# b2 added by a transposing product in the second layer's sum, in place of a repeated copy of all b2

## Chip, cores, metric

The kernel runs on one core of one Trainium2 chip. The metric is the device time of one execution in microseconds (us); the median of several runs counts.

## What is computed

The input x has 32 graphs of 256 nodes with 128 features, in fp32. A graph attention layer is added to x, and after it a mixture of experts:

```python
def _L0_ffn_ref(x, Wr, br, W1, b1, W2, b2):
    logits = xf @ Wr + br                       # 8192 tokens, 64 experts
    topk_logits, topk_idx = jax.lax.top_k(logits, TOP_K)      # TOP_K = 2
    gates = jax.nn.softmax(topk_logits, axis=1)
    ...
    for e in range(E):
        h = jax.nn.relu(xf @ W1[e] + b1[e])     # 128 -> 256
        y = h @ W2[e] + b2[e]                   # 256 -> 128
        out = out + combine[:, e:e + 1] * y
x = x + _L0_gnn_ref(_layernorm(x, axis=-1), adj, L0_gnn_W, L0_gnn_a)
x = x + _L0_ffn_ref(_layernorm(x, axis=-1), L0_ffn_Wr, L0_ffn_br, L0_ffn_W1, L0_ffn_b1, L0_ffn_W2, L0_ffn_b2)
```

So b2[e] is one row of 128 numbers that is added to the result of every token that expert e handles.

## The kernel before

All engines run their own program in one block; semaphores order them. There are three stages.

*Attention and routing.* A software pipeline over the 32 graphs. TensorE (PE), the vector engine (DVE) and ScalarE (ACT) compute attention, the second layer norm, the router's two best experts of each token and each token's place in its expert's region of a DRAM buffer. GpSimd (POOL) then scatters the rows of the graph's 256 tokens there, four indirect DMAs per graph (L449). The first 16 graphs go to early_rows, the others to late_rows. Meanwhile the sync engine (SP) loads x, the small weights, the experts' W1 and W2 in eight parts (L316, L321), the padding rows, and copies what is left over from the early regions to the late ones (L357).

*The plan.* When all tokens are placed, DVE and PE make a table of 192 tiles of 128 rows each: the expert of each tile (tile_e) and its first row (tile_r). PE runs products without use around it (`hold_clock`, L1125) to keep its clock up. SP waits for the last scatters (L383), for the table (L385) and for the copies (L386).

*Experts.* 192 tiles in 24 turns of eight (UN = 8); the first and the last turn are written out and the others are a loop. At the start of each turn every engine reads the turn's table words into registers (`words_of`, L258). For each tile SP loads 128 rows (L396 or L399), PE turns them (L1143), DVE copies them from PSUM (L924), computes the result rows' addresses (L927), copies the expert's two columns of b1 (L931) and its W1 (L932) from w1b to a small buffer; PE makes the hidden layer transposed (L1150, two products), ACT adds b1 and applies relu (L585), PE makes the second layer (L1168, two products summed in PSUM), DVE adds b2 on the way out of PSUM (L961), and POOL scatters the 128 result rows (L457). There are four row buffers and four result buffers (NB = 4), and DVE is three tiles ahead with the weights (AHEAD = 3). Before DVE overwrites a result buffer it waits for the landing of the scatter four tiles back (L959).

*The end.* SP loads the two results of each token back (L409); DVE and ACT weigh them with the gates and add them to x (L972, L978, L596), and SP stores.

How the biases get there: b1 comes as 64 rows of 256 (L333), is transposed by PE (`route_setup`, L1086) and copied by DVE behind each expert's W1 in w1b (L666), so that it lies in columns, one per half of the hidden layer. b2 lies in the tile b2b, 64 x 128 numbers on each of the 128 partitions, that is 4.1 MB. Before that the same memory serves as scratch of the first stage (`early`), so it is loaded in three parts (`load_b2`, L371), when the first stage has finished with each of them. SP issues them behind all of its copies, and DVE waits for them in front of the expert turns (L940).

The ring of b1 columns for the tiles (`bias`, L176) lies in tiles that the first stage used for other things.

## Time and profile before

| | us |
|---|---|
| median of 3 runs | 516.27 |
| lowest, highest | 516.05, 517.57 |
| the profiled execution | 518.14 |
| its span, first to last instruction | 516.2 |
| PE busy with matmuls | 398.2 |
| DVE busy | 394.6 |
| POOL busy | 318.0 |
| ACT busy | 290.0 |

The mean granted clock of PE is 0.914 of full speed. Times in rows are us from the start of the span unless marked ns. Busy times of pipelined instructions overlap, so a busy share does not say what bounds the kernel. A DMA in the chain of waits stands from the start of the instruction that issued it to its landing. Time named "issue" is time in which an engine waited for nothing that the profile shows.

### The profile page before, as it was taken

To read this page: it belongs to the slowest core of one execution; us is meant where nothing else is said; L and a number is where in the kernel's file an instruction comes from. 1 tells how busy PE (TensorE), PEld (TensorE's weight loads), DVE (VectorE), ACT (ScalarE), POOL (GpSimd) and SP (SyncE) were. 2 spreads that over 40 slices of the span, in tenths; PEclk is the share of its full clock that TensorE was granted. 3 is DMA by queue.
4 is the path that set the end of the run, shared out by engine and by line. 5 is a ranking of instruction groups with operands and counts; after the bars stand their busy time and mean duration, and the time that the engine had idled before them with its cause. 6 is when DMAs were issued, how large, how long until landed. Compare 5 with 4: busy or idle time off the path is not lost.

```text
span 516.2 us, 14263 instructions
## 1 busy us (share of the span) xinstructions
PE 398.2 (77%) x3226; PEld 357.8 (69%) x3227; DVE 394.6 (76%) x2084; ACT 290.0 (56%) x902; POOL 318.0 (62%) x345
## 2 busy tenths in 40 slices
PE   7779999998999857298888888888888788884000
PEld 5668888887999735197888778878878788773000
DVE  5799999998899974166877687768767687772595
ACT  3788888886899820044555445444535445442581
POOL 1007777776677777037777777777677777776000
PEclk9999999997999965779999999999989999997555
DMA  6899998795458585833333333333333333220999
GB/s 175 230 238 263 344 329 223 201 244 124 110 135 240 118 250 149 330 72 98 88 103 95 95 91 94 96 96 88 96 84 95 88 89 72 54 54 1 316 347 312
DMA packets 102870, 81.65 MB, mean 158 GB/s; under 512 B 11369, under 2 KB 95546, under 8 KB 102706
## 3 DMA queue, kind: packets, MB, share of 16 engines
q1 hardware_dynamic: 91906, 63.82, 48.3%
q0 software_dynamic: 10240, 17.09, 10.4%
q10 hardware_dynamic: 688, 0.33, 0.3%
q8 instruction: 14, 0.23, 0.2%
q14 instruction: 22, 0.18, 0.1%
HBM read 51.28 MB, written 38.40 MB: 174 GB/s over the span
## 4 chain that ended last, share of the span: by engine, by line
issue 25%; POOL 25%; DMA 18%; DVE 15%; DVEq 7%; PE 5%; ACT 2%; POOLq 1%; SPq 1%; ACTq 0%
DMA expert_results<-tok,dest 11%; POOL late_rows L449 11%; POOL early_rows L449 10%; DVEq L258 5%; POOL expert_results L457 4%; DVE x_all L972 3%; DVE tok L961 2%; DMA early_rows<-tok,dest 2%; DVE x_all L978 2%; DMA late_rows<-tok,dest 2%; DVE dest L927 1%; DMA w1b<-expert_results 1%; DVE wide L924 1%; DVE wide L932 1%; DMA a_sb<-L_gnn_a 1%
## 5 line engine op out<-in xcount | busy, mean ns | idle before, releaser
L457 POOL DMA_INDIRECT expert_results<-tok,dest x192 | 189.4, 987 | 78.6 <-issue 56.6
L1150 PE MATMUL bank<-wide 128*128 128x128 f32 x768 | 124.5, 286 | 27.2 <-DVE wide L932 26.6
L1150 PEld LDWEIGHTS bank<-wide 128*128 128x128 f32 x768 | 103.2, 195 | 35.9 <-DVE wide L932 35.7
L1168 PE MATMUL bank<-w,wide 128*128 x768 | 121.4, 281 | 5.0 <-issue 4.7
L1168 PEld LDWEIGHTS bank<-w,wide 128*128 128x128 f32 x768 | 102.2, 194 | 10.6 <-issue 10.5
L585 ACT ACTIVATE wide<-bank,rden 128x128 f32<-128x128 f32 x192 | 59.9, 363 | 81.5 <-PE bank L1150 80.1
L585 ACT ACTIVATE wide<-bank,negmax 128x128 f32<-128x128 f32 x192 | 60.0, 363 | 68.0 <-PE bank L1150 67.3
L449 POOL DMA_INDIRECT early_rows<-tok,dest x64 | 64.5, 1008 | 54.7 <-DVE dest L788 39.7
L961 DVE TENSOR_TENSOR tok<-bank,b2b 128x128 f32<-128x128 f32 x192 | 55.5, 289 | 31.8 <-DMA expert_results<-tok,dest 29.7
L449 POOL DMA_INDIRECT late_rows<-tok,dest x64 | 61.8, 966 | 23.9 <-issue 18.9
L924 DVE COPY wide<-bank 128x128 f32<-128x128 f32 x192 | 54.7, 285 | 19.5 <-PE bank L1143 14.9
L932 DVE COPY wide<-w1b 128x256 f32 x192 | 64.7, 337 | 0.3 <-issue 0.3
L1143 PE MATMUL bank<-ident,tok 128*128 128x128 f32 x192 | 53.9, 282 | 11.1 <-DMA tok<-early_rows 9.9
L927 DVE SCALAR_TENSOR_TENSOR dest<-tok,cole 128x1 uint32<-128x1 f32 x192 | 40.6, 211 | 28.0 <-issue 28.0
L1023 PE MATMUL bank<-b2b 128*128 128x130 f32 x256 | 36.7, 288 | 3.7 <-ACT b2b L517 3.7
L1143 PEld LDWEIGHTS bank<-ident,tok 128*128 128x128 f32 x192 | 28.0, 146 | 12.4 <-issue 10.1
L1005 PEld LDWEIGHTS bank<-ident,b2b 128*128 128x128 f32 x256 | 34.6, 196 | 1.4
L1023 PEld LDWEIGHTS bank<-b2b 128*128 128x128 f32 x256 | 32.0, 196 | 4.4 <-ACT b2b L517 4.4
L1005 PE MATMUL bank<-ident,b2b 128*128 128x128 f32 x256 | 34.5, 279 | 0.0
L523 ACT ACTIVATE b2b<-bank,rden 128x128 f32<-128x128 f32 x64 | 20.0, 364 | 18.8 <-DVE rden L696 17.6
L510 ACT ACTIVATE b2b<-b2b,negmax 128x256 f32<-128x256 f32 x64 | 29.3, 520 | 0.0
L596 ACT ACTIVATE w1b<-w1b,gate 128x128 f32<-128x128 f32 x64 | 19.6, 387 | 17.2 <-DMA w1b<-expert_results 17.2
(164 smaller groups left out, 714.5 us busy)
## 6 DMA issues: line engine op xcount, KB each, us to landing
tok<-late_rows SPq DMA_DIRECT2D x130, 66.0 KB
w1b<-L_ffn_W SPq DMA_DIRECT2D x8, 1024.0 KB, 9.7
w<-L_ffn_W SPq DMA_DIRECT2D x16, 512.0 KB
w1b<-expert_results SPq DMA_DIRECT2D x8, 1024.0 KB, 11.8
early_rows<-b2b SPq DMA_DIRECT2D x1, 4224.0 KB, 23.1
late_rows<-b2b SPq DMA_DIRECT2D x1, 4224.0 KB, 26.5
late_rows<-early_rows SPq DMA_DIRECT2D x64, 66.0 KB
out<-x_all SPq DMA_DIRECT2D x8, 512.0 KB, 6.3
```

Of the source, the lines that this page charges most:

```text
L449: pool.indirect_dma_start(out=xs_a if g < MID else xs_b, out_offset=bass.IndirectOffsetOnAxis(ap=dest[q][:, TOPK * i + k:TOPK * i + k + 1] ...
L457: pool.indirect_dma_start(out=ys, out_offset=bass.IndirectOffsetOnAxis(ap=ydest[k], axis=0), in_=yout[k % NB], in_offset=None, bounds_chec ...
L585: ins = nc.scalar.activation(hT[q][:, c, :], f_h[q][:, c, :], ACT.Relu, bias=bias[k % NB][:, c:c + 1])
L924: nc.vector.tensor_copy(xT[k % 2], f_xT[k % 2])
L927: nc.vector.scalar_tensor_tensor(out=ydest[k % UN], in0=xin[k % NB][:, D + 1:D + 2], scalar=cole[:, bass.ds(e, 1)], in1=xin[k % NB][:, D:D ...
L932: nc.vector.tensor_copy(wbuf[k % 2], w1b[:, bass.ds(e, 1), 0:HID]).then_inc(fed[k % NB], 1)
L961: nc.vector.tensor_tensor(yout[k % NB], f_y[k % NB], b2b[:, bass.ds(e[k] * D, D)], ALU.add).then_inc(y_done[k % NB], 1)
L1005: ins = mm(ps_z[:, i, j * P:(j + 1) * P], h[g % NH][:, j, 3 + D:4 + D].to_broadcast([P, P]), ident[:, :], **more)
L1023: ins = mm(ps_o[:, i, :], pT[g % 2][:, j, i * P:(i + 1) * P], h[g % NH][:, j, 0:HE], start=(j == 0), stop=(j == GT - 1))
L1143: nc.tensor.transpose(f_xT[k % 2], xin[k % NB][:, 0:D], ident[:, :]).then_inc(x_turned[k % NB], 1)
L1150: ins = mm(f_h[q][:, c, :], wbuf[q][:, c * P:(c + 1) * P], xT[q], start=True, stop=True)
L1168: ins = mm(f_y[k % NB], hT[k % 2][:, c, :], w2[:, bass.ds(e[k], 1), c, :], start=(c == 0), stop=(c == HC - 1))
```

## The change

b2 is loaded once, early, as 64 rows of 128 (32 KB), to a place in w2 that W2's last part overwrites later; SP waits for b1_done before it loads that part. PE transposes it with b1 (a third product in `route_setup`), and DVE copies three columns per expert in place of two into w1b, whose pitch grows from 258 to 259 numbers per expert. Each tile's bias buffer has three columns and memory of its own. The second layer's sum gets a third product: the stationary side is the b2 column repeated 128 times, the moving side is the identity, with the transposing flag, so that row b2 is added for each of 128 tokens. DVE's add becomes a copy. The three late loads of b2, the waits in front of them, and DVE's wait for them go. The scratch memory keeps its size under another name.

```diff
-WB = HID + HC
+WC = HC + 1
+WB = HID + WC
...
+        b2_sb = w2[0:NE, NE - 1, 0, :]
...
-        bias = [negmax[0], negmax[1], rden[0][:, 0, :], rden[1][:, 0, :]]
+        bias = [sb(f"bias{i}", [P, WC]) for i in range(NB)]
...
-        ps_b1 = bank[7][:, 0:HC * NE]
+        ps_b1 = bank[7][:, 0:WC * NE]
...
             sp.dma_start(b1_sb, b1).then_inc(b1_in, 16)
+            sp.dma_start(b2_sb, b2).then_inc(b1_in, 16)
             sp.wait_ge(adj_in, 16 * GT)
...
+                sp.wait_ge(b1_done, 1)
                 load_w1(q)
                 load_w2(q)
             copy_left(turn_of, NE // UN)
 
-            b2_flat = b2.rearrange("e d -> (e d)")
-
-            def load_b2(start, stop):
-                sp.dma_start(b2b[:, start:stop], b2_flat[start:stop].partition_broadcast(P)).then_inc(b2_in, 16)
-
-            sp.wait_ge(o_done, NG)
-            load_b2(0, b2_mid)
-            sp.wait_ge(lg_done, NG)
-            sp.wait_ge(x1_done, NG)
-            load_b2(b2_mid, b2_late)
-            sp.wait_ge(counted, 2)
-            sp.wait_ge(dest_done, NG)
-            sp.wait_ge(gate_sub, 1)
-            load_b2(b2_late, NE * D)
...
                 nc.vector.tensor_copy(w1b[:, :, HID:WB].rearrange("p e c -> p c e"),
-                                      ps_b1.rearrange("p (c e) -> p c e", c=HC)).then_inc(b1_done, 1)
+                                      ps_b1.rearrange("p (c e) -> p c e", c=WC)).then_inc(b1_done, 1)
...
-            dve.wait_ge(b2_in, 16 * 3)
...
-                    nc.vector.tensor_tensor(yout[k % NB], f_y[k % NB],
-                                            b2b[:, bass.ds(e[k] * D, D)], ALU.add).then_inc(y_done[k % NB], 1)
+                    nc.vector.tensor_copy(yout[k % NB], f_y[k % NB]).then_inc(y_done[k % NB], 1)
...
-                pe.wait_ge(b1_in, 16)
+                pe.wait_ge(b1_in, 16 * 2)
                 for c in range(HC):
-                    ins = nc.tensor.transpose(ps_b1[:, c * NE:(c + 1) * NE], b1_sb[:, c * P:(c + 1) * P],
-                                              ident[0:NE, 0:NE])
-                ins.then_inc(b1_ps, 1)
+                    nc.tensor.transpose(ps_b1[:, c * NE:(c + 1) * NE], b1_sb[:, c * P:(c + 1) * P],
+                                        ident[0:NE, 0:NE])
+                nc.tensor.transpose(ps_b1[:, HC * NE:WC * NE], b2_sb, ident[0:NE, 0:NE]).then_inc(b1_ps, 1)
...
                     for c in range(HC):
-                        ins = mm(f_y[k % NB], hT[k % 2][:, c, :], w2[:, bass.ds(e[k], 1), c, :],
-                                 start=(c == 0), stop=(c == HC - 1))
-                    ins.then_inc(y_ps[k % NB], 1)
+                        mm(f_y[k % NB], hT[k % 2][:, c, :], w2[:, bass.ds(e[k], 1), c, :],
+                           start=(c == 0), stop=False)
+                    mm(f_y[k % NB], bias[k % NB][:, HC:WC].to_broadcast([P, P]), ident[:, :],
+                       is_transpose=True, start=False, stop=True).then_inc(y_ps[k % NB], 1)
```

## Rows read from the trace of the kernel before

**Rows 1.** The page, the chain of waits, by engine and by line.
```profile
issue 25%; POOL 25%; DMA 18%; DVE 15%; DVEq 7%; PE 5%; ACT 2%; POOLq 1%; SPq 1%; ACTq 0%
DMA expert_results<-tok,dest 11%; POOL late_rows L449 11%; POOL early_rows L449 10%; DVEq L258 5%; POOL expert_results L457 4%; DVE x_all L972 3%; DVE tok L961 2%; DMA early_rows<-tok,dest 2%; DVE x_all L978 2%; DMA late_rows<-tok,dest 2%; DVE dest L927 1%; DMA w1b<-expert_results 1%; DVE wide L924 1%; DVE wide L932 1%; DMA a_sb<-L_gnn_a 1%
```

**Rows 2.** The page, groups: busy us, mean ns; idle before, with its releaser.
```profile
L457 POOL DMA_INDIRECT expert_results<-tok,dest x192 | 189.4, 987 | 78.6 <-issue 56.6
...
L961 DVE TENSOR_TENSOR tok<-bank,b2b 128x128 f32<-128x128 f32 x192 | 55.5, 289 | 31.8 <-DMA expert_results<-tok,dest 29.7
...
L924 DVE COPY wide<-bank 128x128 f32<-128x128 f32 x192 | 54.7, 285 | 19.5 <-PE bank L1143 14.9
...
L1143 PE MATMUL bank<-ident,tok 128*128 128x128 f32 x192 | 53.9, 282 | 11.1 <-DMA tok<-early_rows 9.9
...
L1005 PE MATMUL bank<-ident,b2b 128*128 128x128 f32 x256 | 34.5, 279 | 0.0
```

**Rows 3.** POOL's waits, 226 to 476 us: us in total, times, longest.
```profile
POOL expert_results L457 <- issue: 56.6, 180, 2.1
POOL expert_results L457 <- DVE tok L961: 22.0, 12, 17.8
```

**Rows 4.** Chain in order of time, 199 to 236: start, us, what.
```profile
206.75 8.17 DMA late_rows<-tok,dest
...
215.96 3.44 DMA tok<-early_rows
...
219.53 0.46 PE bank L1143
...
223.26 0.85 PE bank L1168 x4
...
227.41 0.20 POOL expert_results L457
```

**Rows 5.** DMAs that read or write tok, issued 214 to 245.
```profile
DMA to landing us min/median/max: 2.2/2.3/3.2
```

**Rows 6.** SP's line L371, the three loads of b2.
```profile
L371 SPq DMA_DIRECT2D b2b<-L_ffn_b x3: 358/363/418, 204.9 to 205.9; - x3
...
DMA to landing us min/median/max: 10.2/11.1/13.2
```

**Rows 7.** Stretches: us, PE, PEld, DVE, ACT, POOL busy, clock, DMA share, GB/s.
```profile
208.00:210.00 2.00, 1.67 (x16) 1.24 (x13) 0.09 (x1) 0.00 (x0) 0.00 (x0) 1.00 0.90 320
...
214.00:216.00 2.00, 0.00 (x0) 0.00 (x0) 0.00 (x0) 0.00 (x0) 0.00 (x0) 0.50 1.01 418
...
220.00:225.00 5.00, 4.43 (x21) 4.24 (x21) 2.96 (x17) 1.25 (x4) 0.00 (x0) 0.50 0.21 46
```

**Rows 8.** The chain, 0 to 45 us; last, the issue of b1's load.
```profile
11.97 0.28 PE bank L1086 x2
...
18.30 0.31 DVE w1b L666
...
b2b<-L_ffn_b SPq DMA_DIRECT2D x1, 64.0 KB, 4.4
```

**Rows 9.** Instructions by time, one turn: start, us, what, idle before.
```profile
338.54 0.29 DVE L961 TENSOR_TENSOR tok<-bank,b2b 128x128 f32<-128x128 f32 x1
...
338.64 0.71 PE L1150 MATMUL bank<-wide 128*128 128x128 f32 x4 [1.07 <-DVE wide L932]
...
340.05 1.03 POOL L457 DMA_INDIRECT expert_results<-tok,dest  x1 [0.30 <-issue]
340.08 0.14 PEld L1143 LDWEIGHTS bank<-ident,tok 128*128 128x128 f32 x1
...
341.08 0.14 PEld L1143 LDWEIGHTS bank<-ident,tok 128*128 128x128 f32 x1
...
345.69 0.27 PE L1143 MATMUL bank<-ident,tok 128*128 128x128 f32 x1
...
346.71 0.29 DVE L924 COPY wide<-bank 128x128 f32<-128x128 f32 x1
```

More of the change, by code:

```diff
@@ L71, in build @@
         w2 = sb("w2", [P, NE, HC, D])
-        b2b = sb("b2b", [P, NE * D])
+        scratch = sb("scratch", [P, NE * D])
         used = [0]
@@ L76, in early @@
             n = int(np.prod(shape)) * mybir.dt.size(dt) // 4
-            v = b2b[0:parts, used[0]:used[0] + n]
+            v = scratch[0:parts, used[0]:used[0] + n]
             used[0] += n
@@ L107, in build @@
         logv_h, y0_h, ysq_h, rstd_h = (early(HT) for _ in range(4))
-        b2_mid = used[0]
         elu = [early(GT, D) for _ in range(2)]
@@ L113, in build @@
         br_parts = [early(NE, dt=BF16, parts=1) for _ in range(3)]
-        b2_late = used[0]
         hot = [early(GT, TOPK, NE, dt=BF16) for _ in range(2)]
@@ L197, in build @@
         x_in = [sem(f"x_in{i}") for i in range(len(X_TILES) - 1)]
-        w_in, a_in, route_in, b1_in, adj_in, w1_in, w2_in, b2_in = (
-            sem(s) for s in ("w_in", "a_in", "route_in", "b1_in", "adj_in", "w1_in", "w2_in", "b2_in"))
+        w_in, a_in, route_in, b1_in, adj_in, w1_in, w2_in = (
+            sem(s) for s in ("w_in", "a_in", "route_in", "b1_in", "adj_in", "w1_in", "w2_in"))
         pads_out = sem("pads_out")
```

## Prediction

> **What bounds the kernel now.** I read the chain of waits first. Its lines name the scatters of the routing stage (L449), then the scatters of expert results (L457), and two DMA landings; the engines that compute are a small part [rows 1]. So the first question for every edit is whether it lies under GpSimd (POOL), which issues the scatters, or in a hole where POOL has nothing to issue.
>
> The groups by line give POOL's pace in the expert stage: 192 scatters of 987 ns [rows 2]. The list of POOL's own waits in that stage gives 56.6 us of "issue" in 180 pauses, 0.31 us each, and 22.0 us of waiting for the vector engine's L961, of which 17.8 is the single wait before the first tile [rows 3]. A tile therefore costs 0.99 + 0.31 = 1.30 us, and 192 of them 249 us. That is the whole expert stage, and TensorE (PE), the vector engine (DVE) and ScalarE run under it.
>
> The stretch between the stages is the hole. The last scatter of the routing stage is issued at 206.75 and takes 8.17 us to land; the sync engine (SP) waits for it (L383), then needs 1.05 us to read its first row numbers, and issues the first tile's load at 215.96. That lands after 3.44 us; PE starts at 219.53, at the low clock (a group of four products takes 0.85 us), and POOL's second result scatter stands at 227.41, from where the even pace begins [rows 4]. Neither landing is normal. Around the start of the expert stage a DMA that touches the same tiles (both the scatters and the loads, 66 KB) lands in 2.2 to 3.2 us, 2.3 in the middle [rows 5]. What is different before 219: SP issued the three parts of b2, repeated for 128 partitions, at 204.9 to 205.9, and they took 10.2 to 13.2 us to land [rows 6], so to about 219. In those us the DMA engines are busy 0.90 to 1.01 of the time at 320 to 418 GB/s while every compute engine is idle after 209.7 [rows 7].
>
> **The change part by part.**
>
> *The late load of b2 goes (4.1 MB).* The last routing scatter then lands without that company. I bound it by the same rows: 2.3 us (middle) to 3.2 us (longest) [rows 5], and take 2.7, since some copies issued by SP just before it are still on the way. Gain 8.17 - 2.7 = 5.5 us, bounds 5.0 and 5.9; no more than 8.17 can be had, and nothing if something else delays it (a rival below). The first tile's load falls from 3.44 to 2.3 us: gain 1.1, bounds 0 and 1.2. What is late next? DVE, which writes the tables that SP and PE wait for, has all but 0.09 us of its work behind it at 208, and PE's clock-holding products end at 209.7 [rows 7]; the scatter would land at 206.75 + 2.7 = 209.45, SP would issue at 210.5, and the load would land at 212.8. Nothing else is later than that, so the whole 6.6 us should come out of the hole. DVE's wait for b2 costs nothing today, as its first tile comes after the last part of b2 has landed.
>
> *The early load of b2 (32 KB), a third transposing product at L1087, a DVE copy of three columns in place of two at L666.* SP issues b2 behind b1, in time that it spends waiting for adj. b1's load is among SP's first and lands 4.4 us after its issue, and PE takes it at 11.97 [rows 8], some 4 us later; the second load, of half the size and issued right behind, is covered; without that cover PE would wait the difference. The two products of L1086 cost 0.28 us of the chain, so one more is 0.14; the copy of 128 elements is 0.31 us of the chain, and 64 more are about 0.07 by the 128-element copies at 282 to 290 ns and one element a cycle of the same engine [rows 2, 8]. Both stand on the chain of the first us, in front of POOL's first scatter, and everything behind shifts by it: +0.2 us, bounds 0 and 0.4. The new wait of SP for b1_done comes more than 150 us after that event: nothing.
>
> *Each tile's add of b2 (L961) becomes a copy.* 192 adds from PSUM take 289 ns in the mean, 192 copies from PSUM of the same shape (L924) 285 [rows 2]: 4 ns each, on an engine that POOL's pace covers. Nothing. The bias copy has one more element: nothing for the same reason, and its own tiles in place of borrowed ones change no wait.
>
> *Each tile gets a tenth pass on PE.* A plain fp32 product is two passes here: L1005's 128 products, 4 for each of 32 graphs, stand as 256 matmuls; a transposing one is a single pass, L1143's 192 products stand as 192 [rows 2]. A repeated column as the stationary side, which L1005 already has, loads like any other. A tile now has 4 + 1 + 4 = 9 passes in a step of 1.00 us (341.08 - 340.08) [rows 9], 0.11 each, so the new step is 1.11 us. The mean of 1.30 us hides that, but the work comes in turns of eight tiles, 10.33 us long by POOL, and once per turn DVE stops to read the turn's expert numbers into registers. I follow one turn [rows 9]. DVE's stop makes PE wait 1.07 us, to 338.64. From there PE runs six steps to the transposition at 345.69, which ends at 345.96, and DVE takes it at 346.71, since it first waits for a result buffer. PE's lead is 0.75 us. Six added passes take 0.67 of it; PE's own pauses for DVE inside the six steps can give back some tenths. The lead stays at 0.1 to 0.5 us. So POOL remains the bound: cost 0, bounds 0 and 0.2 us per turn. POOL has its own reserve too: the first tile of a turn is added at 338.54 to 338.83 and scattered at 340.05, 0.9 us more than the 0.3 that issue needs [rows 9]. It helps against single delays, not against a loop longer than 10.33 us.
>
> *The ramp.* POOL's second scatter hangs on two second-layer sums at the low clock. A pass costs 0.85/4 = 0.21 us there [rows 4], two of them: +0.4 us, bounds 0 (if the clock is up) and 0.5.
>
> A rule that speaks against the edit: in the window from 208 to 210 PE was busy 1.67 of 2 us at a granted clock of 1.00, and after idling it is granted 0.50 at 214 to 216, still 0.50 at 220 to 225 while 4.43 of 5 us are busy [rows 7]. The Trainium skill (TensorE: Matmul & The Clock Gate, Part 4) says that a transposing product does not count as activity for the clock as others do. By that rule the tenth pass doesn't help the clock to rise, and dilutes the eight passes that do; by the rows, one of nine is such a pass already and the stage still reaches full clock. By the rows the sum stays at -6.0; by the rule a clock that stays low or falls takes it all back, which is the last rival, worked out there from rows.
>
> **The sum.** -5.5 - 1.1 + 0.2 + 0.4 = -6.0 us. Against the profiled execution: span 516.2 to 510.2, its time 518.1 to 512.1. That execution lies 1.9 us above the median of the runs, 516.27, which has no profile; taken from the median the forecast is 510.3.
>
> **The rivals.**
>
> *The clock survives the shorter hole.* PE's idle time shrinks from 9.9 to about 3 us. On the path from 219.53 to POOL's second scatter lie four transpositions and five groups of four passes, 24 in all: 24 x 0.21 = 5.1 us at the low clock [rows 4], and half at the high one. With the two new passes at half price too, a further gain of 2.6 + 0.2: 507.5. Against it: the clock had fallen by 214 to 216 although the holding products ended only at 209.7 [rows 7], and 3 us of idling reach to about 213.
>
> *The turn becomes PE's.* If the step grows by a little more than 0.11 us (a pause between a plain and a transposing product), the lead is used up and each of the 24 turns is longer by 0.1 to 0.2 us: 512.7 to 515.1. If the new product takes two passes like L1005's, six steps grow by 1.33 us against a lead of 0.75; the turn then is 0.3 to 0.6 us longer, +7 to +14 us, 517 to 524, slower than before. It ends on the slower side from 6.0/24 = 0.25 us per turn on. For it speaks the small lead, against it that L1143 and L1086 have single passes and the new product has their form.
>
> *b2 wasn't what delayed the landing.* The chain has another slow landing, that of early_rows, 2% of the span [rows 1], at a time when b2 is far away, so other traffic can do the same. Then only the load's 1.1 us come off against 0.6 of costs: 515.8. Against it: after 205 no other transfer is left beside the scatters than SP's last copies, and 320 to 418 GB/s [rows 7] is far more than these.
>
> *The clock falls inside the expert stage.* At 0.21 us a pass [rows 4] a step of ten is 2.1 us, 0.8 more than POOL's 1.30. From 8 tiles on at the low clock the gain of 6.0 is gone; a whole stage would cost some 160 us. The passes that counted until now are as many per turn as before, hence little chance.
>
> **How the numbers follow.** Forecast (510.3) 66 in 100; clock survives (507.5) 10; turn slightly longer (512.7 to 515.1) 8; two passes (517 to 524) 6; b2 innocent (515.8) 7; clock lost 3. About 0.3%, 1.5 us, is what a measurement of this kernel can tell from no change. Faster: 66 + 10 + 8 = 84; same: 7 + 1 for the edge of the slightly longer turn = 8; slower: 8. The forecast's own bounds are 509.2 (gains of 5.9 and 1.2, no costs) to 512.2 (gains of 5.0 and 0, costs of 0.4 and 0.5); with the surviving clock below and part of the longer turns above, the range is 507.2 to 514.0.
>
> **What would show each step.** The SP wait for the last routing scatter shrinks from 8.17 us to under 3.5, and the first load lands in about 2.3. The granted clock shows a low stretch at the start of the expert stage that ends some 5 us after PE's restart. L457 keeps 987 ns and 0.31 of issue, with no new waits for DVE behind the third tile. The new product stands as 192 matmuls, and a PE step in a burst is 1.11 us. The prediction is wrong if the landing stays above 5 us, if POOL's list of waits shows DVE once per turn, or if the new product appears 384 times.

## The result, and the profile after

| | before | changed |
|---|---|---|
| median of 4 runs each, us | 516.82 (516.05 to 517.57) | 509.69 (508.81 to 511.41) |
| ratio, with its 95% interval | | 0.9866 (0.9835 to 0.9898) |
| profiled execution, us (span) | 518.14 (516.2) | 508.81 (506.8) |
| mean granted clock | 0.914 | 0.930 |

The changed kernel is faster, by 7.1 us in the medians, where 6.0 was forecast. In a second measurement, with the kernel before beside it on another chip, it was at 511.45 us (6 runs) against 515.88: ratio 0.9898 (0.9865 to 0.9931), which is 4.4 us less in the medians and 5.3 by the ratio. The profiled execution is the fastest of its four, and that of the kernel before, 518.14, is slower than its four other runs, so the 9.4 us between the two spans are more than the change brings on the average.

First the page of the changed kernel: the chain of waits by engine, then the groups that answer to [rows 2] (busy us, mean ns; idle before, with its releaser).

```profile
DVE 25%; issue 23%; DMA 19%; POOL 18%; DVEq 6%; PE 4%; ACT 1%; POOLq 1%; SPq 1%; ACTq 0%
...
L446 POOL DMA_INDIRECT expert_results<-tok,dest x192 | 189.4, 986 | 73.3 <-issue 53.3
...
L949 DVE COPY tok<-bank 128x128 f32<-128x128 f32 x192 | 55.1, 287 | 26.1 <-DMA expert_results<-tok,dest 22.8
L913 DVE COPY wide<-bank 128x128 f32<-128x128 f32 x192 | 55.0, 286 | 20.2 <-PE bank L1130 17.6
...
L1130 PE MATMUL bank<-ident,tok 128*128 128x128 f32 x192 | 52.9, 276 | 4.5 <-DMA tok<-early_rows 3.4
L1157 PE MATMUL bank<-ident,bias 128*128 128x128 f32 x192 | 52.6, 274 | 0.0
```

Behind the deleted lines everything has moved up: L446 is the scatter of results (L457 before), L949 the copy that was the add L961, L1130 the transposition (L1143), and L1157 the new product. It stands as 192 matmuls, one pass for each tile. The scatter has kept its 0.99 us, and the copy takes 287 ns where the add took 289. PE's wait for its tiles (9.9 us at L1143 in [rows 2]) is down to 3.4.

The hole between the stages, in the chain of the changed kernel in order of time (start, us, what), beside [rows 4]:

```profile
203.05 2.57 DMA late_rows<-tok,dest
...
208.88 3.20 DMA tok<-early_rows
...
212.13 0.47 PE bank L1130
212.60 0.47 issue
213.07 1.22 PE bank L1155 x4
214.29 0.21 PE bank L1157
```

The last routing scatter lands after 2.57 us instead of 8.17. A load is still on the chain, but it is another one: the fourth tile's, issued at 208.88. The first tile's load no longer stands there. The timeline of the same stretch (start, us, what, idle before with its releaser) shows both:

```profile
206.62 0.37 SPq L385 DMA_DIRECT2D tok<-early_rows  x1
...
208.58 0.30 PE L1130 MATMUL bank<-ident,tok 128*128 128x128 f32 x1 [3.17 <-DMA tok<-early_rows]
...
209.55 0.33 PE L1130 MATMUL bank<-ident,tok 128*128 128x128 f32 x1 [0.67 <-DMA tok<-late_rows]
...
212.13 0.47 PE L1130 MATMUL bank<-ident,tok 128*128 128x128 f32 x1 [0.25 <-DMA tok<-early_rows]
...
215.76 0.99 POOL L446 DMA_INDIRECT expert_results<-tok,dest  x1 [11.75 <-DVE tok L949]
...
217.89 0.99 POOL L446 DMA_INDIRECT expert_results<-tok,dest  x1 [1.13 <-DVE tok L949]
```

From issue to PE's start the first load takes 208.58 - 206.62 = 1.96 us. The line at 209.55 is the second tile, for whose load PE waits another 0.67 us. And the stretches, which answer to [rows 7] (us; PE, PEld, DVE, ACT, POOL busy; clock; DMA share; GB/s):

```profile
206.00:208.00 2.00, 0.00 (x0) 0.00 (x0) 0.00 (x0) 0.00 (x0) 0.00 (x0) 1.00 0.14 28
208.00:210.00 2.00, 0.75 (x5) 0.59 (x6) 0.77 (x5) 0.00 (x0) 0.00 (x0) 1.00 0.41 87
210.00:212.00 2.00, 1.78 (x9) 1.18 (x7) 1.28 (x8) 0.70 (x3) 0.00 (x0) 0.57 0.30 66
...
214.00:216.00 2.00, 2.00 (x11) 2.00 (x10) 0.68 (x4) 0.60 (x2) 0.24 (x1) 0.50 0.15 34
216.00:218.00 2.00, 2.00 (x15) 2.00 (x15) 1.08 (x8) 0.61 (x3) 0.87 (x2) 0.72 0.24 67
...
222.00:460.00 238.00, 217.42 (x1843) 205.84 (x1841) 176.63 (x916) 115.71 (x370) 180.12 (x183) 1.00 0.34 86
```

The DMA engines, busy 0.90 to 1.01 of the time before, are nearly idle (0.14) when the first tile is loaded.

### The profile page after: what moved, and what is told of

It reads as the page before. It is cut to its first block, busy times and chain, and to the rows that moved or that the text cites. A ratio compares the mean times of both kernels' runs of the same rounds, so it can differ in the third digit from the quotient of the medians.

```text
span 506.8 us, 14452 instructions
## 1 busy us (share of the span) xinstructions
PE 406.3 (80%) x3419; PEld 370.3 (73%) x3420; DVE 395.4 (78%) x2084; ACT 290.5 (57%) x902; POOL 318.0 (63%) x345
## 4 chain that ended last, share of the span: by engine, by line
DVE 25%; issue 23%; DMA 19%; POOL 18%; DVEq 6%; PE 4%; ACT 1%; POOLq 1%; SPq 1%; ACTq 0%
DMA expert_results<-tok,dest 12%; POOL early_rows L438 10%; DVEq L259 5%; POOL expert_results L446 5%; POOL late_rows L438 3%; DVE x_all L959 3%; DVE scratch L677 2%; DVE tok L949 2%; DVE x_all L965 2%; DMA early_rows<-tok,dest 2%; DVE tok L739 2%; DMA x_all<-x 1%; DVE scratch L753 1%; DVE stats L703 1%; DVE scratch L690 1%
## 5 line engine op out<-in xcount | busy, mean ns | idle before, releaser
L446 POOL DMA_INDIRECT expert_results<-tok,dest x192 | 189.4, 986 | 73.3 <-issue 53.3
L574 ACT ACTIVATE wide<-bank,bias 128x128 f32<-128x128 f32 x384 | 120.3, 364 | 143.2 <-PE bank L1137 137.8
L1137 PE MATMUL bank<-wide 128*128 128x128 f32 x768 | 121.2, 281 | 17.0 <-DVE wide L921 16.8
L949 DVE COPY tok<-bank 128x128 f32<-128x128 f32 x192 | 55.1, 287 | 26.1 <-DMA expert_results<-tok,dest 22.8
L1130 PE MATMUL bank<-ident,tok 128*128 128x128 f32 x192 | 52.9, 276 | 4.5 <-DMA tok<-early_rows 3.4
L1157 PE MATMUL bank<-ident,bias 128*128 128x128 f32 x192 | 52.6, 274 | 0.0
L1010 PE MATMUL bank<-scratch 128*128 128x130 f32 x256 | 36.6, 287 | 3.8 <-ACT scratch L506 3.8
L920 DVE COPY bias<-w1b 128x3 f32 x192 | 39.0, 203 | 0.0
L992 PEld LDWEIGHTS bank<-ident,scratch 128*128 128x128 f32 x256 | 34.3, 195 | 1.4
L1010 PEld LDWEIGHTS bank<-scratch 128*128 128x128 f32 x256 | 31.9, 195 | 4.5 <-ACT scratch L506 4.5
L992 PE MATMUL bank<-ident,scratch 128*128 128x128 f32 x256 | 34.3, 278 | 0.0
L1130 PEld LDWEIGHTS bank<-ident,tok 128*128 128x128 f32 x192 | 27.6, 144 | 5.4 <-issue 3.4
L512 ACT ACTIVATE scratch<-bank,rden 128x128 f32<-128x128 f32 x64 | 20.1, 365 | 17.3 <-DVE rden L685 15.9
L585 ACT ACTIVATE w1b<-w1b,gate 128x128 f32<-128x128 f32 x64 | 19.6, 387 | 17.2 <-DMA w1b<-expert_results 17.2
```

The source lines that it names most:

```text
L446: pool.indirect_dma_start(out=ys, out_offset=bass.IndirectOffsetOnAxis(ap=ydest[k], axis=0), in_=yout[k % NB], in_offset=None, bounds_chec ...
L574: ins = nc.scalar.activation(hT[q][:, c, :], f_h[q][:, c, :], ACT.Relu, bias=bias[k % NB][:, c:c + 1])
L949: nc.vector.tensor_copy(yout[k % NB], f_y[k % NB]).then_inc(y_done[k % NB], 1)
L992: ins = mm(ps_z[:, i, j * P:(j + 1) * P], h[g % NH][:, j, 3 + D:4 + D].to_broadcast([P, P]), ident[:, :], **more)
L1010: ins = mm(ps_o[:, i, :], pT[g % 2][:, j, i * P:(i + 1) * P], h[g % NH][:, j, 0:HE], start=(j == 0), stop=(j == GT - 1))
L1130: nc.tensor.transpose(f_xT[k % 2], xin[k % NB][:, 0:D], ident[:, :]).then_inc(x_turned[k % NB], 1)
```

## The experiments

The milestones that the comparisons use, from the timelines of the profiled executions, in us. The two columns in bold are one kernel before and one changed kernel again; why two of each are needed is told at once.

| | before | **before again** | changed | **changed again** |
|---|---|---|---|---|
| last routing scatter issued | 206.75 | 203.35 | 203.05 | 204.20 |
| first tile's load issued | 215.96 | 208.52 | 206.62 | 207.54 |
| PE's first tile | 219.53 | 219.57 | 208.58 | 209.49 |
| POOL's 2nd result scatter | 227.41 | 227.13 | 217.89 | 219.11 |
| its 9th | 236.43 | 236.30 | 227.47 | 229.52 |
| its 192nd, the last | 474.75 | 474.72 | 465.69 | 468.38 |
| span | 516.2 | 516.7 | 506.8 | 509.4 |

**The kernel before, unchanged.**

> The kernel before, unchanged, profiled a second time. It tells how much of the 9.4 us between the two profiled spans belongs to the change. In the first profile the clock fell to half for 6.8 us at 123.5, after PE had idled 1.89 us in the middle of the routing stage; in the profile of the changed kernel PE idled 1.06 us there and the clock held, and POOL's 72nd scatter stood 3.8 us earlier. Theory A (chance of the run): this low stretch is no property of either kernel; a second profile can lack it, and its 72nd scatter then stands near 132 and its span near 512.5; the ratio to before is 1.000. Theory B (the change removes it, through the early stage): the second profile has it again, 72nd scatter at 135.6, span 516.

517.82 us (10 runs), 1.0029 (1.0006 to 1.0051) of the 516.77 beside it: two sets of the same kernel differ by 0.3%, and the interval leaves out 1, so a difference of that size says nothing here. Theory A's scatter stood where it said (132.2), but the span didn't come down: 516.7 in place of 512.5. The profile tells why. The chain, with SP's last copy of left-over rows (it lands at 207.62):

```profile
204.75 2.87 DMA late_rows<-early_rows
```

and the timeline of the same kernel:

```profile
203.35 0.96 POOL L449 DMA_INDIRECT late_rows<-tok,dest  x1 [0.30 <-issue]
...
205.48 1.37 SPq L371 DMA_DIRECT2D b2b<-L_ffn_b  x3
...
208.52 0.35 SPq L396 DMA_DIRECT2D tok<-early_rows  x1
...
219.57 0.66 PE L1143 MATMUL bank<-ident,tok 128*128 128x128 f32 x2 [13.16 <-DMA tok<-early_rows]
```

Here the last routing scatter was issued 3.4 us earlier than in the first profile and 2.1 us ahead of b2, and SP's waits show none for it. SP issued the first tile's load 7.44 us earlier. And PE started at 219.57, as it had at 219.53: now the tile's load took 11 us (208.52 to 219.57). So neither landing of [rows 4] has a length of its own. Where they end is set by b2's transfer. Its three parts in the first profile (KB, us to landing):

```profile
b2b<-L_ffn_b SPq DMA_DIRECT2D x1, 2499.0 KB, 10.2
b2b<-L_ffn_b SPq DMA_DIRECT2D x1, 973.0 KB, 13.2
b2b<-L_ffn_b SPq DMA_DIRECT2D x1, 624.0 KB, 11.1
```

The part of 2499 KB, issued first at 204.92, lands at 215.1, and the scatter, issued behind it, at 214.92. The last part lands at about 219.1 and the tile's load at 219.40, and in the second profile at 219.2 and 219.43. What was late before that end had no price.

What had been late is in the routing stage. Windows of the first profile of the kernel before and, in the second fence, of this one (columns as in [rows 7]):

```profile
126.00:130.00 4.00, 4.00 (x21) 3.79 (x21) 2.70 (x16) 1.72 (x6) 1.99 (x3) 0.50 0.23 68
```

```profile
126.00:130.00 4.00, 4.00 (x40) 3.67 (x40) 4.00 (x23) 3.94 (x14) 3.09 (x4) 1.00 0.26 76
```

In the first profile PE had idled for 1.89 us up to 121.90 and then worked at the low clock, and POOL's scatters fell some 3.5 us behind. In this one it idled for 1.32, the clock stayed at 1.00, and so it did in every other profile of this study. So it is no property of the kernel. It cost nothing there, since PE's first tile came at 219.53 in the one and at 219.57 in the other.

**The late load put back into the changed kernel.** The data goes to memory that nobody reads; the vector engine waits for it as before. The three parts are issued in a row here and are 1249, 347 and 2500 KB.

```diff
+            sp.wait_ge(gate_sub, 1)
+            for start, stop in ((0, 2498), (2498, 2498 + 694), (2498 + 694, NE * D)):
+                load_b2(start, stop)
...
+            dve.wait_ge(b2_in, 16 * 3)
```

> The changed kernel with the 4.1 MB of b2 loaded late again, in three parts to the same memory, behind the same waits, and with DVE's wait for them; nobody uses them. Theory A (the load's company in the DMA engines is the whole gain): the landing of the last routing scatter is 8 us again, the first tile's load 3.4, and the time is that of before plus the ramp's new passes, 516.5 to 517.5. Theory B (the gain comes from elsewhere, the copy in place of the add or the first stage): the time stays near 510. An outcome between, 512 to 514, would say that part of the gain is the landing and part something else.

516.12 us (10 runs), ratio 0.9995 (0.9967 to 1.0022): the gain is gone, with the tenth pass and the rest of the change in place. Theory A's time, 516.5 to 517.5, was 0.4 us too high. The chain:

```profile
204.03 7.08 DMA late_rows<-tok,dest
...
212.15 6.57 DMA tok<-early_rows
```

The two landings have shared the delay out anew (8.17 and 3.44 before, 7.08 and 6.57 here). The scatter again lands with the first part (211.1 and 210.9), the load with the last (218.7 and 218.6), and PE starts at 218.85.

**The late load taken out of the kernel before.** Nine passes, and the add of the vector engine in place, but it leaves b2 out: the add reads one fixed stretch of memory in place of the expert's row.

```diff
-            load_b2(b2_late, NE * D)
-            dve.wait_ge(b2_in, 16 * 3)
-                                            b2b[:, bass.ds(e[k] * D, D)], ALU.add)
+                                            b2b[:, 0:D], ALU.add)
```

(The other two parts of the load go too.)

> The kernel before without the three late loads of b2 and the waits in front of them. It leaves b2 out: DVE adds a fixed stretch of the scratch memory instead, by the same instruction. Theory A (the load alone): 5.5 us from the scatter's landing, and of the first load's 1.1 only what the fourth load leaves; the changed kernel's PE waited for its fourth tile until 212.1 although its first came at 208.6. So 6 us faster than before, 510 to 511.5, within 1 us of the changed kernel. Theory B (the new form of the add matters): it gains less than 3 us.

507.57 us (4 runs), 0.9847 (0.9793 to 0.9900), faster than the 510 to 511.5 expected. PE starts at 208.88. With the run before, this gives the answer from both sides: the gain comes from taking the load away. The changed kernel's 0.9866 and 0.9898 lie a little higher, but the intervals overlap, so no price of the rest of the change can be told from this. In both runs waits go or come with the load; the next two tell them apart from it.

**A quarter of the load.** 1024 of the 4096 KB in one DMA, at the same place, with SP's waits in front of it and the vector engine's for it.

```diff
+            load_b2(0, NE * D // 4)
```

> The changed kernel with a late load of 1.05 MB, a quarter of the 4.1, issued by SP where the full one stood, with DVE's wait. At the 300 GB/s that the full one reached it is done 3.5 us and a landing of 2 after its issue at 205, near 210.5. If the end of the transfer sets PE's start: PE starts near 211 in place of 208.6, of which the fourth tile's load (212.1 in the changed kernel) hides most: 510 to 511.5. If any late load delays the scatter's or the tile loads' landing by a fixed amount: 514 and more.

511.12 us (10 runs), 0.9907 (0.9875 to 0.9940). SP's first load is issued at 208.68 and PE starts at 210.69, 1.2 to 2.1 us behind the changed kernel, 8.2 us ahead of the full load. So the waits, which are the same as with the full load, aren't the price: most of it goes with the bytes. The landing of the last scatter has taken the delay alone (5.08 us): the transfer ends at 208.3, before the tile's load begins. Of the 9.4 to 10.3 us by which the full load holds PE's start up, the quarter takes 1.2 to 2.1, somewhat less than its share; the scatter's landing and SP's reading would have taken most of its time anyway.

**The full load on another queue.** ScalarE issues it; SP's queue holds nothing but the copies and the tiles, SP waits for nothing more than in the changed kernel, and nobody waits for the data before the last tile. (The table of left-over rows gets memory of its own, since the load would overwrite it.)

```diff
+            act.wait_ge(pads_out, 32)
+            for start, stop in ((0, 2498), (2498, 2498 + 694), (2498 + 694, NE * D)):
+                act.dma_start(scratch[:, start:stop], b2_flat[start:stop].partition_broadcast(P)).then_inc(b2_in, 16)
```

> The changed kernel with the 4.1 MB loaded late to the scratch memory by ScalarE's queue in place of SP's, issued once the tile table is ready (about 203), and waited for only behind the last tile; left_src has memory of its own. A second profile of the kernel before (its last routing scatter issued 3.4 us earlier, landed undelayed, and the first tile's load then 10.91 us under way, PE again at 219.5) says that not the scatter's landing but the end of b2's transfer sets PE's start. Theory Q (order: SP's loads stand behind b2 in SP's own queue): the first loads land in 2.3 to 4 us, PE starts before 211 and the time is within 1.5 us of the changed kernel, 509 to 511. Theory S (share: the transfer fills the DMA engines for about 14 us whoever issued it): the first loads land only when it is done or take 6 us and more, PE starts after 214, and the time is 513 to 517.

517.18 us (10 runs), 1.0035 (1.0016 to 1.0055), as theory S has it. The timeline:

```profile
205.98 1.32 ACTq L577 DMA_DIRECT2D scratch<-L_ffn_b  x3
...
207.18 0.38 SPq L385 DMA_DIRECT2D tok<-early_rows  x1
...
216.47 0.44 PE L1142 MATMUL bank<-ident,tok 128*128 128x128 f32 x1 [8.40 <-DMA tok<-early_rows]
...
220.25 0.47 PE L1142 MATMUL bank<-ident,tok 128*128 128x128 f32 x1 [3.33 <-DMA tok<-late_rows]
```

The first tile's load took 9.29 us (207.18 to 216.47) though it had SP's queue to itself, and the second tile's, issued at 208.12, 12.09 by the chain. So the order in one queue isn't the cause. From 212 to 218 the mean busy share of the core's 16 DMA engines is 0.94 to 1.01, which fits transfers that meet in these engines; whether they meet there or in the memory that they write was not told apart. POOL's second result scatter stands at 226.77, where the kernel before has it at 227.41 and 227.13: the same hole, made from another queue.

**The tenth pass taken out of the changed kernel.** It leaves b2 out.

```diff
-                           start=(c == 0), stop=False)
-                    mm(f_y[k % NB], bias[k % NB][:, HC:WC].to_broadcast([P, P]), ident[:, :],
-                       is_transpose=True, start=False, stop=True).then_inc(y_ps[k % NB], 1)
+                                  start=(c == 0), stop=(c == HC - 1))
+                    ins.then_inc(y_ps[k % NB], 1)
```

> The changed kernel without the third product of the second layer's sum, so without b2: nine passes per tile in place of ten. Theory A (the tenth pass is hidden except at the low clock of the ramp): 0.3 to 0.6 us faster than the changed kernel, too little to tell apart, and POOL's pace from its tenth scatter on is unchanged, 10.33 us per turn. Theory B (the tenth pass takes PE to its limit in some turns): 2 us or more faster, and POOL's waits for DVE behind the ramp disappear.

509.24 us (4 runs), 0.9860 (0.9818 to 0.9903), against 0.9866 with the pass: nothing that can be told apart. POOL needs 238.0 us from its ninth scatter to its last without it, 238.2 and 238.9 with it in the two profiles of the changed kernel (237.7 with the late load back), and 238.3 and 238.4 in the kernel before.

**The tenth pass made two.** The product as a plain one, so that a tile has eleven passes.

```diff
-                       is_transpose=True, start=False, stop=True)
+                       start=False, stop=True)
```

> The changed kernel with the third product of the second layer's sum as a plain fp32 product, two passes in place of one, eleven passes per tile. Theory A (the prediction's account of a turn): PE's lead is used up, a step is 1.22 us, each turn is 0.3 to 0.6 us longer than POOL's 10.33: 516 to 523, and POOL waits for DVE once per turn. Theory B (PE's pauses inside the turn give room): the turn stays at 10.33 us and only the ramp costs 0.4 us: 510 to 511.

513.04 us (10 runs), 0.9942 (0.9921 to 0.9963): below theory A's 516 to 523 and above B's 510 to 511. In the page the product now stands as 384 matmuls:

```profile
L1157 PE MATMUL bank<-ident,bias 128*128 128x128 f32 x384 | 74.3, 275 | 0.0
```

The stretch from 240 to 360 shows what that leaves of PE. First its window in the changed kernel, then in this one:

```profile
240.00:360.00 120.00, 110.07 (x936) 104.37 (x935) 90.28 (x464) 58.90 (x188) 91.65 (x94) 1.00 0.37 96
```

```profile
240.00:360.00 120.00, 117.81 (x1018) 114.34 (x1017) 88.95 (x463) 57.75 (x185) 91.96 (x93) 1.00 0.36 94
```

and the waits there (us in total, times, longest), of this kernel:

```profile
POOL expert_results L446 <- issue: 25.9, 85, 0.3
...
POOL expert_results L446 <- DVE tok L949: 2.4, 8, 0.3
...
DVE tok L949 <- DMA expert_results<-tok,dest: 0.4, 2, 0.3
```

PE is busy 117.8 of 120 us. The vector engine, which waited 7.1 us for result buffers in the changed kernel, is hardly ever early any more. POOL's wait for it, which in the changed kernel shows twice in that stretch (0.6 us), now shows eight times in less than twelve turns. That is the sign that the prediction had named for this rival, but it says little by itself: each such wait is 0.3 us long, as long as POOL's pause with nothing to wait for. The plain proof is the turn. POOL's and PE's lines of one turn and the next:

```profile
321.65 0.71 PE L1137 MATMUL bank<-wide 128*128 128x128 f32 x4 [0.29 <-DVE wide L921]
...
322.88 0.99 POOL L446 DMA_INDIRECT expert_results<-tok,dest  x1 [0.30 <-DVE tok L949]
...
332.11 0.71 PE L1137 MATMUL bank<-wide 128*128 128x128 f32 x4 [0.22 <-DVE wide L921]
...
333.33 0.99 POOL L446 DMA_INDIRECT expert_results<-tok,dest  x1 [0.30 <-DVE tok L949]
```

Both are 10.45 us apart. Counted by POOL's scatters, 19 of 22 turns are 10.37 to 10.46 us here, where most of the changed kernel's are 10.30 to 10.33. So PE has become the bound, for some 0.13 us per turn. The time from the ninth scatter to the last grows to 240.3, by 1.4 to 2.1 us, not by 7 to 14.

**The changed kernel again.**

> The changed kernel, unchanged, profiled and timed again, for a tighter ratio and a second set of rows. If the gain is what the shorter hole gives, less what the ramp gives back: ratio 0.984 to 0.988, PE's first expert product near 208 to 211, set by SP's last copies or the last scatter, whichever lands later, and the first turn longer than 11 us. If the first profile was a lucky one: ratio above 0.989.

511.45 us (6 runs), 0.9898 (0.9865 to 0.9931), milestones in the table above. The ratio lies just above 0.989, where the expectation had put a first profile that was a lucky one. PE's first tile comes 0.9 us later than in the first profile, and by POOL's ninth result scatter the lag has grown by another 1.1 us. Of the lag at the last routing scatter, 1.15 us, 0.82 already stands at the fourth (42.79 against 41.97): nothing hides it any more.

**What the ramp leaves.** The ramp is the stretch from PE's first tile to POOL's even pace. Four kernels go after it; first more clock-holding products between the stages.

```diff
-GAP_WARM = (8, 20, 26)
+GAP_WARM = (8, 20, 56)
```

> The changed kernel with 30 more clock-holding products behind the tile table (56 in place of 26), 0.107 us each, so that PE idles 3 us less and is free again just when the first tile arrives, at 208.6. Theory A (the idle stretch lets the clock fall at 210.3): the clock stays up through the ramp, the passes before POOL's second scatter cost half, and the time is 1.5 to 2.6 us below the changed kernel, 507 to 508. Theory B (the ramp hangs on the fourth tile's load and the clock falls anyway in PE's pauses between 209 and 213): within 0.7 us of the changed kernel.

506.74 us (4 runs), 0.9836 (0.9804 to 0.9868). All four runs (506.39 to 507.45) lie below all ten of the changed kernel (508.75 at the lowest), though these were taken on other chips. The time is a little better than theory A's, but not by its means alone: PE still idles for 3.26 us before the first tile, and the clock still falls, but for less time: 0.68 in 210 to 212, 0.50 in 212 to 214, 0.97 in 214 to 216, where the changed kernel had 0.57, 0.50 and 0.50. And PE takes the fourth tile at 211.85 without a wait.

Then the order of the first turn: the first result's product and copy ahead of the fourth tile's transposition and weights.

```diff
-                    if not last or k + 3 < UN:
+                    if (not last or k + 3 < UN) and not (first and k == 0):
...
+                    if first and k == 0:
+                        to_turn(dma_counts, 3)
```

(On the vector engine likewise: the copy of the first result goes ahead of the fourth tile's steps.)

> The changed kernel with one step of the first turn turned round on PE and DVE: the first tile's second layer and its copy come before the turning of the fourth tile and its weights. In the profile of the changed kernel PE stood until 212.1 for the fourth tile's load although everything for the first tile's result was there at 211. Theory A (the fourth load is what is late next): POOL's first scatter comes 1.0 us or more earlier after the first load than before (that distance was 7.2 us), and the time falls by 0.5 to 1.5 us. Theory B (the passes at the low clock bound the ramp): the first scatter is earlier, but the third is not, and the time is the same.

507.21 us (5 runs), 0.9835 (0.9806 to 0.9863). The timeline:

```profile
206.25 0.37 SPq L385 DMA_DIRECT2D tok<-early_rows  x1
...
211.37 1.16 PE L1159 MATMUL bank<-w,wide 128*128 x4
...
214.00 0.99 POOL L446 DMA_INDIRECT expert_results<-tok,dest  x1 [10.11 <-DVE tok L949]
```

From the first load's issue to the first result's scatter it takes 7.75 us, against 9.14 and 9.44 in the two profiles of the changed kernel. There the second-layer products started at 213.07, behind a transposition that had waited for its load until 212.13. The two intervals measured on this chip, 0.9806 to 0.9863 here and 0.9865 to 0.9931 for the changed kernel, just don't touch, and all five runs (506.78 to 507.68) lie below all six (508.75 to 512.63); with the changed kernel's first interval it overlaps. So faster than the changed kernel is likely; faster than the kernel before is certain.

Both together, and then with still more holding products:

```diff
-GAP_WARM = (8, 20, 26)
+GAP_WARM = (8, 20, 56)
```

> The order of e10_first_result_first with the 56 clock-holding products of e7_hold_gap, whose low stretch was 3.4 us long in place of 6.8. If the two act on the same ramp and add up: 506 or a little below, 3 us or more under the changed kernel. If the clock alone counts: as e7_hold_gap, 506.7.

508.28 us (6 runs), 0.9837 (0.9803 to 0.9872), slower than either theory's time.

```diff
-GAP_WARM = (8, 20, 26)
+GAP_WARM = (8, 20, 72)
```

> As e11_order_and_hold with 72 products, so that 1.7 us more of PE's idle time is filled. If the clock then never falls before the expert stage: 504.5 to 505.5. If the products now run past the first tile's arrival and hold PE up: no faster than e11_order_and_hold.

508.52 us (5 runs), 0.9858 (0.9827 to 0.9888). Neither adds to what each edit gave alone, as the second expectation allowed for the 72 products. With 72 products the clock did stay at 1.00 in every window from 206 to 220, and from the first load's issue to the ninth result scatter it took 18.3 us, the shortest of all (20.9 and 22.0 in the changed kernel, 19.6 with the new order alone). The chain has PE in it without a break:

```profile
204.04 7.97 PE bank L1116 x72
```

The first tile's load was issued at 209.03 here, behind SP's last copies of the routing stage, and would have let PE start at about 211.0, 1.96 us later as in the changed kernel; the products held PE until it started on the tile at 211.85. What the clock gained, the start lost: 0.85 us by the products, and 2.8 by the load's issue, which stood at 206.25 with the new order alone. Whether the longer hold has a part in that later issue wasn't tested. The median is no better than with either edit alone.

## Why the prediction was right, and where only its sum was

**Which cause: right.** The late load of b2 was the price: with it back the ratio is 0.9995, and the kernel before without it has 0.9847. "b2 wasn't what delayed the landing" has fallen.

**The landing (-5.5) and the first load (-1.1): right sizes of the landings, wrong sum.** The prediction said 2.7 and 2.3 us; the changed kernel has 2.57 and, to PE's start, 1.96. But the term that counts, PE's start, moved from 219.53 to 208.58, and in the second pair from 219.57 to 209.49: 10 to 11 us, not 6.6. The step that failed is the one that took the two landings as delays of two transfers and laid the undelayed ones end to end behind the scatter of that profile, 206.75. The end of the hole hung on b2's end, at 219, in both profiles, 3.4 us apart in the scatter's issue; 206.75 was itself late by these 3.4 us, behind the stretch of low clock in the routing stage, and b2's end covered that. The right subtraction is 219.5 less what comes next without b2: the last scatter as other executions have it (203.1 to 204.2), its landing, SP's reading and the load, 5.3 to 5.5 us in all. One profile can't show how late 206.75 was, but [rows 4 and 6] give a hint of the rest: the load of the first tile, issued 10 us behind b2's last part, lands with it at 219. And a thing learned with it: what happens in the routing stage was free before and isn't any more. SP's first load went out at 206.2 to 209.0 in the kernels without the full load, behind the last scatter in some and behind its own last copies (L359) in others: 2.8 us that come and go between executions.

**The ramp (+0.4): right in kind, too small.** From PE's start to POOL's second scatter it took 7.9 us before (227.41 - 219.53; 7.6 in the second profile), and 9.3 and 9.6 in the changed kernel: +1.4 to +2.1. The two added passes at the low clock are 0.21 us each, as forecast (214.29 in the chain), so they give 0.4. Most of the rest is waits that b2 had hidden. The first tile was so late before that the loads of the next tiles, issued meanwhile, had landed with it or soon after: PE's only pause between 220 and 229 was 0.57 us for the vector engine. Now PE pauses 0.67 us for the second tile's load, 0.25 for the fourth's, which is issued at 208.88 and lands 3.20 us later, and 0.47 of issue behind it (0.51, 0.38 and 0.46 in the second profile), and the transposition that wants the fourth tile stands in front of the first result. With the order turned, PE's start to the second scatter takes 8.1 us, the 7.6 to 7.9 of the kernel before and about the two passes. With 56 holding products and the old order it takes 7.3, so the clock has a part in the ramp too; how the two share it isn't settled. It was the question "what is late next" that stopped one step short: it was asked of the first tile, not of the second and the fourth.

**The first turns (not in the sum).** From the second to the ninth scatter 9.0 and 9.2 us became 9.6 and 10.4: +0.4 to +1.4. It fits that the clock is low for longer behind PE's first tile (8.5 us and more, 6 before) and that ten passes are longer than nine there; the two weren't measured apart.

**The steady turns (0): right.** Nothing in the time from the ninth scatter to the last. The turn of [rows 9] in the changed kernel, by the timeline:

```profile
329.51 0.71 PE L1137 MATMUL bank<-wide 128*128 128x128 f32 x4 [0.76 <-DVE wide L921]
...
329.95 0.14 PEld L1130 LDWEIGHTS bank<-ident,tok 128*128 128x128 f32 x1
...
331.06 0.14 PEld L1130 LDWEIGHTS bank<-ident,tok 128*128 128x128 f32 x1
...
336.73 0.27 PE L1130 MATMUL bank<-ident,tok 128*128 128x128 f32 x1
...
337.43 0.29 DVE L913 COPY wide<-bank 128x128 f32<-128x128 f32 x1
```

A step is 331.06 - 329.95 = 1.11 us, as worked out. The seventh transposition ends at 337.00 and is taken at 337.43: a lead of 0.4 us where 0.1 to 0.5 was forecast. It was 0.75 before. From PE's restart to the end of that transposition it takes 337.00 - 329.51 = 7.49 us, and in the turn of [rows 9] 345.96 - 338.64 = 7.32: of the 0.67 us that six passes are worth, only 0.17 show, and some 0.5 were given back inside the stretch, which the prediction had called some tenths. PE's stop in front of it has shrunk too, from 1.07 to 0.76 us.

**The turn becomes PE's: the mechanism right, its price too high.** With eleven passes it does come, in most turns. The price was worked out as 1.33 us of growth less 0.75 of lead, 0.3 to 0.6 us per turn. It is about 0.13: turns of 10.44 us in place of 10.31. What was mis-sized is the slack. It isn't the lead alone: PE's pauses shrink as well. Its stop for the vector engine is 1.07 us in the kernel before, 0.76 in the changed one and 0.29 with eleven passes, and from 240 to 360 PE is idle for 16.4, 9.9 and 2.2 us. The prediction had named these pauses and left them without a price. The medians are 1.6 and 3.4 us above the two of the changed kernel, still faster than before.

**The clock.** It neither survived the hole nor was lost in the stage. PE idled for 3.17 us instead of 9.9 (1.77 in the second profile), and the granted clock still fell to its lower level (1.2 GHz), in 210 to 212, after PE's restart. It stayed there until about 217, 8.5 us behind PE's first tile (some 5 were forecast, and the kernel before has about 6), and in the second profile until about 220. In 222 to 460 it was 1.00. The Trainium skill (TensorE: Matmul & The Clock Gate, Part 4) says that a transposing product doesn't count as PE activity in the same way. No effect of that can be seen here: the kernel without the tenth pass has 0.50 up to 218 too, and 0.98 in 218 to 220.

**The start (+0.2).** The copy of three columns stands on the chains of the two profiles with 0.40 and 0.41 us, where that of two had 0.31: close to the 0.07 forecast. POOL's fourth routing scatter stands at 42.09 and 42.03 in the two profiles before, at 41.97 and 42.79 in the two of the changed kernel, and from 41.1 to 42.8 in the others, so +0.2 can't be seen there.

**The total.** By the first pair of spans -9.4, by the second -7.3, by the medians -7.1 and -4.4, against -6.0. Of the two spans' differences 0.3 and 1.0 us arise behind the last result scatter, where the change does nothing. That the forecast came out so near is in part luck, because two errors stood against each other: PE's start was put 3.5 to 4.4 us too late, and the ramp with the first turns was short of 1.4 to 3 us. The first pair of profiles flatters the change: it sets one of the slower executions of the one kernel beside the fastest of the other.

## What to carry to other kernels

When a small transfer lands late, look for a big one under way beside it, on any queue, and measure the hole from the big one's end, not from the small one's issue. When such a cover is taken away, go through what it hid for every tile in flight and not for the first one alone, and look at more than one profile, since accidents earlier in the program have a price from then on. Whether an engine can take another pass per tile is read from the lead that it hands over once per turn and from its own pauses inside the turn, which shrink when it has more to do; count both.

## What the runs showed of the hardware

- In these runs a large DMA delayed a small one on another queue as much as on its own. The first tile's 66 KB came to PE in 2.0 us undisturbed; issued within about 3 us behind 4096 KB repeated over 128 partitions, in about 11 us on the same queue, and in 9.3 and 12.1 (the second tile) on another. A quarter of the large load, finished first, left the small one at 2.0.
- An accumulating, transposing fp32 product with a repeated column as its stationary side adds a row to a sum for one pass: a step of PE grew from 1.00 to 1.11 us at the full clock; as a plain product it is two (384 matmuls for 192).
- PE's granted clock fell after 3.17 us of idling in front of the expert stage, in the second profile after 1.77 and another 0.51, and after 1.89 in the middle of the routing stage; it did not fall there after 0.83, 1.06 and 1.32. With clock-holding products that ran until the first tile it stayed at 1.00.
